# Reciprocal square roots in nine VectorE instructions: one tuned Newton step and one step of the next order

### What does this kernel compute?

```python
def _layernorm(x, axis=-1, eps=1e-05):
    m = jnp.mean(x, axis=axis, keepdims=True)
    v = jnp.var(x, axis=axis, keepdims=True)
    return (x - m) / jnp.sqrt(v + eps)
...
# layer 0
deg = jnp.maximum(K.sum(axis=-1), EPS)
d = jax.lax.rsqrt(deg)
K = K * d[:, :, None] * d[:, None, :]
...
# layer 3, batch normalisation over all graphs, and the graph's degrees
Hn = ((Hf - mean) * jax.lax.rsqrt(var + BN_EPS) * gamma + beta).reshape(batch, l, c)
d = A.sum(axis=2)
A_norm = jnp.sqrt(d)[:, :, None] * A * jax.lax.rsqrt(d)[:, None, :]
...
h = jnp.maximum(_layernorm(x, axis=-1), 0.0)
x = x + _L0_gnn_ref(h, adj, L0_gnn_U, L0_gnn_w_scale)
h = jnp.maximum(_layernorm(x, axis=-1), 0.0)
x = x + _L1_gnn_ref(h, adj, L1_gnn_W, L1_gnn_a)
h = jnp.maximum(_layernorm(x, axis=-1), 0.0)
x = x + _L2_gnn_ref(...)
h = jnp.maximum(_layernorm(x, axis=-1), 0.0)
x = x + _L3_gnn_ref(...)
```

### What was edited?

The helper keeps its two instructions that form the first guess by integer arithmetic, with another constant. Its three Newton steps of three instructions each become one Newton step of three with other constants, and one step of four instructions that uses the square of the residual as well. The counts that semaphores wait for follow: 11 instructions to 9.

```diff
-RSQRT_STEPS = 11
+RSQRT_STEPS = 9
...
-    ch.link(eng.tensor_scalar(yi, t.bitcast(I32), -1.0, 1597463007.0, ALU.mult, ALU.add))
-    for _ in range(3):
-        ch.link(eng.scalar_tensor_tensor(out=t, in0=y, scalar=-0.5, in1=y, op0=ALU.mult, op1=ALU.mult))
-        ch.link(eng.tensor_tensor(t, t, x, ALU.mult))
-        ch.link(eng.scalar_tensor_tensor(out=y, in0=t, scalar=1.5, in1=y, op0=ALU.add, op1=ALU.mult))
+    ch.link(eng.tensor_scalar(yi, t.bitcast(I32), -1.0, 1595932665.0, ALU.mult, ALU.add))
+    ch.link(eng.scalar_tensor_tensor(out=t, in0=y, scalar=-0.703952253, in1=y, op0=ALU.mult, op1=ALU.mult))
+    ch.link(eng.tensor_tensor(t, t, x, ALU.mult))
+    ch.link(eng.scalar_tensor_tensor(out=y, in0=t, scalar=0.703952253 * 2.38924456, in1=y, op0=ALU.add, op1=ALU.mult))
+    ch.link(eng.scalar_tensor_tensor(out=t, in0=y, scalar=0.6123724357, in1=y, op0=ALU.mult, op1=ALU.mult))
+    ch.link(eng.tensor_tensor(t, t, x, ALU.mult))
+    ch.link(eng.scalar_tensor_tensor(out=t, in0=t, scalar=-2.0412414523, in1=t, op0=ALU.add, op1=ALU.mult))
+    ch.link(eng.scalar_tensor_tensor(out=y, in0=t, scalar=1.875, in1=y, op0=ALU.add, op1=ALU.mult))
...
-        DEG_STEPS, V_STEPS = 3 + RSQRT_STEPS, 107
+        DEG_STEPS, V_STEPS = 3 + RSQRT_STEPS, 101
...
-        F_SUMS, F_FOLD, F_ALL = 1, 21, 22
+        F_SUMS, F_FOLD, F_ALL = 1, 19, 20
```

### What does the profiler show before the change?

The page is one execution under the profiler, slowest core; times in us unless marked ns, Lnnn a source line. Parts: engine busy times, 40 slices in busy tenths (PEclk is TensorE's granted clock), DMA queues, the critical chain, the costliest instruction groups (busy, mean ns, idle before and its releaser), DMA issues. The chain is left out here.

```text
span 2546.0 us, 64968 instructions
## 1 busy us (share of the span) xinstructions
PE 2246.4 (88%) x26935; PEld 1794.3 (70%) x26935; DVE 1870.2 (73%) x4276; ACT 1452.5 (57%) x2842; POOL 474.3 (19%) x472
## 2 busy tenths in 40 slices
PE   4788888888887689999999989989999999999978
PEld 2466676666565577787787787787788778778758
DVE  5687687687685676886886887788688688688444
ACT  2876876866866472483474375267267258248204
POOL 2554554554552000000000000000000000000010
PEclk7888887897898889899899899899899999989986
DMA  5776776676775500440350260170071061052015
GB/s 153 214 222 179 212 222 180 211 221 178 213 218 168 174 2 18 141 142 2 126 174 1 89 211 2 48 252 2 34 232 35 26 214 62 18 180 79 2 73 145
DMA packets 210071, 323.03 MB, mean 127 GB/s; under 512 B 63346, under 2 KB 137202, under 8 KB 209778
## 3 DMA queue, kind: packets, MB, share of 16 engines
q1 hardware_dynamic: 209778, 318.88, 39.9%
HBM read 301.99 MB, written 16.84 MB: 125 GB/s over the span
## 5 line engine op out<-in xcount | busy, mean ns | idle before, releaser
L569 PE MATMUL acc<-vec,mat 128*128 128x130 f16 x4096 | 439.3, 225 | 30.7 <-DVE vec L1410 23.3
L1027 POOL TENSOR_TENSOR mat<-scr,mat 128x512 f16<-128x512 f32 (+3 forms) x320 | 358.8, 1124 | 377.2 <-ACT mat L799 377.0
L571 PE MATMUL acc<-vec,mat 128*128 128x65 f16 x4096 | 425.9, 196 | 0.0
L569 PEld LDWEIGHTS acc<-vec,mat 128*128 128x128 f16 x4096 | 381.0, 100 | 35.4 <-DVE vec L1410 24.7
L571 PEld LDWEIGHTS acc<-vec,mat 128*128 128x128 f16 x4096 | 372.7, 100 | 5.9
L637 PE MATMUL acc<-cat,scr 128*128 128x130 f16 x2048 | 354.7, 220 | 15.7 <-DVE scr L1337 15.7
L637 PE MATMUL acc<-vec,scr 128*128 128x130 f16 x2048 | 354.3, 220 | 0.0
L637 PE MATMUL acc<-vec_d,cols 128*128 128x130 f16 x2048 | 354.1, 219 | 0.0
L878 ACT ACTIVATE scr<-cols,s2st 128x512 bf16<-128x512 f32 x512 | 328.1, 714 | 5.8 <-PE acc L637 4.3
L837 ACT ACTIVATE mat<-tp 128x512 f16<-128x512 f32 x365 | 216.2, 597 | 159.7 <-PE tp L553 159.0
L1231 DVE SCALAR_TENSOR_TENSOR mat<-tp,mat 128x512 f16<-128x512 f32 x365 | 248.5, 689 | 64.3 <-ACT mat L837 46.0
(11 more groups left out here) (247 smaller groups left out, 4678.0 us busy)
## 6 DMA issues: line engine op xcount, KB each, us to landing
rows<-in_adj_dram SPq DMA_DIRECT2D x384, 512.0 KB, 4.8
cols<-in_adj_dram SPq DMA_DIRECT2D x96, 512.0 KB, 5.5
cols<-in_adj_dram SPq DMA_DIRECT2D x32, 384.0 KB, 4.8
rows<-in_adj_dram SPq DMA_DIRECT2D x32, 256.0 KB, 2.6
x_scratch<-xt SPq DMA_DIRECT2D x16, 512.0 KB, 4.1
v_scratch<-yred SPq DMA_DIRECT2D x8, 520.0 KB, 2.9
mat<-v_scratch SPq DMA_DIRECT2D x8, 520.0 KB, 5.5
cat<-in_x_dram SPq DMA_DIRECT2D x8, 512.0 KB, 4.3
```

Source lines behind the costliest of these rows:

```text
L569: pe.matmul(a[:, o:o + 2 * D], mat[:, j, i, 0, :], vec[:, j, :], start=(j == 0), stop=False, skip_group_check=True)
L571: ins = pe.matmul(a[:, o:o + D], mat[:, j, i, 1, :], vec[:, j, 0:D], start=False, stop=(j == NB - 1), skip_group_check=True)
L1027: pool.tensor_tensor(mat[:, n, m0:m1, 1, :], k_f32_b[:, ck % 2, 0:(m1 - m0) * P].rearrange("p (i c) -> p i c", c=P), mat[:, n, m0:m1, 0, : ...
```

### How fast was the old version?

| | before |
|---|---|
| time, median of 3 runs | 2557.56 us |
| time of the profiled execution | 2547.89 us |
| span of the profiled execution | 2546.0 us |
| TensorE matmul busy | 2246.4 us (88%) |
| VectorE busy | 1870.2 us (73%), 4276 instructions |
| ScalarE busy | 1452.5 us (57%) |
| GpSimd busy | 474.3 us (19%) |
| mean granted TensorE clock | 0.897 of full speed |

### Faster or slower?

The kernel needs nearly the same time, 0.26% less.

The kernel after takes 2550.60 us, the median of 22 runs (2543.93 to 2558.11); the kernel before, timed beside it, takes 2558.16 us (2548.31 to 2564.00). The ratio is 0.9974, with a 95% interval from 0.9966 to 0.9983: 7.6 us are gained by the medians, 6.7 us by the ratio, and 4.3 to 8.7 us by the interval. The profiled execution after took 2553.78 us, longer than the profiled one before; two single executions differ by more than the change is worth, so that spans are no measure here and stretches within them are.

The account below looks back on a forecast made before the run. The prediction took TensorE (88% busy) to bound the kernel, so VectorE's time counts only where TensorE waits for a root's chain to end. Its terms summed to 4 to 5.5 us, 0.2%, giving 2553 us, between 2546 and 2559 us.

Parts of the forecast that it names:

- The other way out: First stage: earlier vectors worsen TensorE's order with ScalarE and VectorE or its clock; about 2566 us; slower by over 0.3%: 0.07.
- the root of the first stage's layer norm: First stage's layer norms: VectorE comes back sooner to its chunks, which may return 1 us.
- the degrees' root counts: First stage: TensorE waits six times, 16.5 us, for vectors made from this root; shortening it gives 2.5 to 3.4 us.
- nothing between layers 1 and 2: Layer 1 to layer 2: the shorter chain ends into the same matmuls of zeros, so eight calls gain nothing.
- The last graph: Layer 3 of the last graph, where TensorE waits 7.4 us: second-half root gives 0.42 us, joint root perhaps 0.3 us.
- the last stage: The last stage's single call of the root may return 0.4 us.
- the last graph's other root: The joint root in the last graph's layer 3: perhaps 0.3 us gained.
- the first graph's norm ahead of layer 1: The norm ahead of layer 1: its call was taken as hidden, with no gain.

### Why the prediction came out as it did

The time was forecast at 2553 us, 4.6 us below the kernel before (its terms add up to 4.6 to 5.5 us, where it says 4 to 5.5), and 2550.6 us was measured, 7.6 us below it by the medians and 6.7 us by the ratio. The sum was near, but two of its terms were the wrong way round: one call got about 2 us too little and another about 2 us too much. That these errors cancel is luck. The other way out, that vectors ready earlier change the order or TensorE's clock and cost time, to about 2566 us, rests on no row of the trace, and it didn't come: the slowest of 22 runs took 2558.1 us.

- **The main cause: the root of the first stage's layer norm.** The first stage builds a matrix for each of eight graphs in chunks. The forecast gave this root 1 us in all, since it counted VectorE's time only where TensorE waits for the end of a root. Here TensorE doesn't wait for the root itself; the chunks behind it come later. With the change's nine instructions at this place alone the first stage ended 3.2 us sooner (790.2 to 787.0 us), which is 8 x 0.42 = 3.4 us to within the 1.1 us that this end repeats; and with the Newton steps left out there the first stage lost 23.6 us and the kernel took 2531.9 us. Chunks of the matrix pass from TensorE through VectorE, ScalarE and GpSimd in turn, and while VectorE runs a root of 4.13 us and the next chunk comes through, GpSimd stands idle for 2.79 us; in the kernel after the two numbers are 3.70 and 2.37. This is the largest part of the gain that the trace shows. That the chunks' tiles have two buffers each and so leave no store of work to fill the pause is argued; no run changes their number.

- **The step that failed: that the degrees' root counts, for 2.5 to 3.4 us.** This root follows a sum over the chunks, once in each graph, and TensorE's product with the vectors made from it waits for it. The term was taken from TensorE's wait for these vectors, 16.5 us in six times, so 2.75 us on average. That average joined 6.1 us of one graph, 3.0 us of three and 0.6 to 0.8 us of two, and took no account of what runs ahead of the wait: ten matmuls of zeros, which end 2.1 us after the degrees' sum at the full clock and up to 5.7 us after it where the clock was half as they began, while the vectors come at 5.1 us before and 4.7 us after. In the profiled execution after, the zeros outlasted the vectors in five of seven graphs, and the product started at 5.0 to 5.5 us there; in two it started at 4.7. Over the seven graphs the products started 0.7 us sooner in all than in the kernel before, and the wait of the eighth graph, which has no zeros, is 0.4 us shorter: about 1.1 us for this call. With the Newton steps left out in it, nine instructions less and not two, the first stage still ended only 1.2 us sooner. The wait of one execution was read as if it would be there in the next.

- **Right: nothing between layers 1 and 2.** The transposes come 13.9 us after layer 1 in all eight graphs, before and after, because 64 matmuls of zeros hold TensorE. With the roots of the second stage cut to their guess, nine zeros fewer brought 16.1 us.

- **The last graph, 0.4 to 0.7 us, and the last stage, 0.4 us.** TensorE's waits fell from 7.4 to 7.0 and from 4.3 to 3.9 us: 0.4 us each. The 0.3 us that the last graph's other root, shared by layer 3's norm and its degrees, was given on top didn't come.

- **Missed: the first graph's norm ahead of layer 1.** It was called hidden, as it is in the other graphs. But the first graph has no graph before it to hide behind; TensorE's wait there fell from 16.4 to 15.9 us.

These parts make 3.2 + 1.1 + 0.4 + 0.4 + 0.5 = 5.6 us, within the measured 4.3 to 8.7 us. What is left to the median of 7.6 us isn't shown. With all four roots of the second stage at nine instructions less, the run gained 7 to 16 us where its waits show 3.7, so some of the rest may come from that stage; its graphs take 197 to 203 us with the granted clock, in one execution as in another, and no run here separates the two.

### What carries over to other kernels?

A short chain that VectorE runs between the chunks of a pipeline cost its whole length in each round here, and no total of TensorE's waits named it. Look at the chain's place for what the engine behind it does meanwhile; as that engine may be idle elsewhere too, leave the chain out there and measure. Ahead of a wait, ask what the waiting engine was given to do there: matmuls of zeros hid a shorter chain, and whether they did changed with the clock from one execution to the next. To size a saving that is smaller than the spread of the runs, leave out the whole chain at one call at a time, and date the end of a stage by an instruction that stands once in each round.

### What did the runs show of the hardware?

Two small VectorE instructions of the root in the first stage's layer norm take 1.12 and 1.09 us, where their like take 0.17. Both started while GpSimd was in a 128x512 instruction (335.42 to 336.71 and 336.89 to 338.04) and ended within 0.05 us of its end; the trace counts this as VectorE's busy time, not as a wait. The Trainium skill, SBUF — State Buffer, section "Who interferes with whom", has it that a VectorE instruction with two inputs in SBUF contends with a GpSimd instruction that reads SBUF, that some single-input ones do in a mode that takes both ports, and that the later one is blocked until the first ends. The trace agrees, in 0.17 us of work that took 1.1; that the first of the two, which has one input, ran in such a mode isn't shown. The change keeps both instructions in that place, so this cost of 1.9 us a graph is still there (1.13 and 1.08 us after).

Ten matmuls of 512 columns took 2.33 us at a granted clock of 1.00 and 4.21 us where the stretch ahead of them was granted 0.50. The Trainium skill, TensorE: Matmul & The Clock Gate, section "What's actually happening", names the two levels, 2.4 and 1.2 GHz. The rows agree: 4.21 us is less than twice 2.33 us because the clock had come up before the last of them (0.53 granted over the ten, 1.00 over the 5.6 us behind them), and the product behind them began with matmuls of 0.22 us. Which of the two a graph met differed between executions, with like code in the first stage too: the ten zeros ran at the full clock from their start in graphs one to three of the kernel before and in two to four of the run with the second stage's roots cut to their guess. In the kernel after it was one of seven graphs, and none in the run with nine instructions in the first stage's layer norm alone.
